# An attention and feed-forward layer on eight cores: the complex feed-forward product as three products of half depth, with the early loads and steps in another order

## The chip, the cores and the metric

The program runs on all 8 cores of one Trainium2 chip. Each core takes 2 of the 16 sequences and shares nothing with the others but the memory that the weights are read from. The metric is the device time of the slowest core in microseconds (us), the median of several runs.

## The reference, cut to what is computed

```python
x = x + layernorm(attn(layernorm(x)))      # x: 16 sequences x 2048 x 1024, f32
x = x + layernorm(ffn(layernorm(x)))
# attn: q = x@Wq (16 heads of 64), k, v = x@Wk, x@Wv (4 heads of 64), rotary, causal softmax, @Wo
# ffn: W_real, W_imag are 512x512, unfolded from G1, G2
x_real, x_imag = split(x, 2, axis=-1)
out_real = x_real @ W_real.T - x_imag @ W_imag.T + bias_real
out_imag = x_real @ W_imag.T + x_imag @ W_real.T + bias_imag
out = concatenate([out_real, out_imag], axis=-1)
```

## The kernel before, in words

A core works on 32 tiles of 128 rows (16 tiles for each of its two sequences). For one tile g the steps are these. `load` brings x, `st1`, `ag1`, `ep1` (VectorE) and `r1`, `n1`, `xb` (GpSimd) normalise it to bf16, and it is transposed (`xtd` by DMA; for the first three tiles `xp` by TensorE and `xc` by VectorE). Three jobs `qkv` of 8 matmuls each (128 deep, 512 columns) give v with k, and q in two halves; `rot` (VectorE) and `rotp` (GpSimd) apply the rotary factors. `sq` (ScalarE), `nt` (TensorE), `bmax`, `krun`, `bprod`, `cb` (VectorE) and `bsq` (GpSimd) work out the bound `cbias` that the exponentials subtract, so no exponential of a tile starts before its `cb`. Then come scores (`s`), exponentials (`exp`, ScalarE, one for two score banks of 512) and products with v (`av`): tile i of a sequence has 2(i+1) of the exponentials and 16(i+1) matmuls of 65 columns, so late tiles of a sequence carry most of the attention work. `rec` and `norm` divide, `ctd` transposes by DMA, two jobs `wo` of 8 matmuls project, `we`, `st2`, `x1` and `st3` (VectorE) normalise, add and take statistics, `x1b` (GpSimd) writes bf16, `x1d` transposes by DMA, two jobs `ffn` of 8 matmuls multiply with an 8 x 128-row weight that holds W_real and W_imag in both signs, and `fe`, `st4`, `x2` (VectorE), `y` (GpSimd) and `yo` finish the tile.

The order on each engine is fixed when the kernel is built. `plan` plays the steps through with assumed durations: each engine takes the first ready step by the number in `side` (low goes first), TensorE takes scores first, then products with v, then dense jobs, the most urgent first by tile number plus an offset (`w` for `wo`, `f` for `ffn`: a large offset lets these jobs fall behind). Every engine then executes its list in that order, so a step that waits holds up all that stands behind it on its engine.

TensorE has two modes here. Scores and most dense work are matmuls of 64 rows, two at a time on the two halves of the array (`d` in the plan's list, one time slot for up to two of them); transposes, products with v and some dense work take all 128 rows (`f` is one such dense matmul, also one slot). The plan counts a price for every change between the two modes (`PE_SWITCH`).

The bias of q, k, v and of the ffn sits in the last weight row: column 1023 of the normalised x is set to 1, and the true last row of the weight is subtracted from all others (`sub` for qkv, its row broadcast by the DMA `ctxt<-wlast`; `fsub` for the ffn). The ffn weights are built at the start: TensorE writes four banks for the real and four for the imaginary part, ScalarE and VectorE copy each bank twice, with its sign.

## Time and profile before

| | us |
|---|---|
| median of 3 runs | 833.89 (832.08 to 834.46) |
| the profiled execution | 835.77 |
| its span on the slowest core (core 3), from first to last instruction | 834.2 |
| spans of the eight cores | 824.5 to 834.2 |
| busy in that span: TensorE, VectorE, ScalarE, GpSimd | 758.1, 590.8, 621.6, 507.2 |

The profiled execution is one run; 1.6 us of it lie outside the span, and it is 1.9 us above the median. The page's line of granted clocks stands at 9 to 10 tenths nearly throughout and at 7 to 8 in the early slices. A busy share says little by itself here: the share of an engine has to be read stage by stage, against the number of exponentials and dense jobs in that stage.

### The profile page before, as it was taken

How to read it: one execution, taken by the hardware profiler on the slowest of the kernel's cores; microseconds unless marked ns; L12 is line 12 of the kernel's file. 1: busy time of each engine (PE TensorE's matmuls, PEld its weight loads, DVE VectorE, ACT ScalarE, POOL GpSimd, SP SyncE). 2: the span in 40 equal slices, each digit the busy share in tenths (PEclk: the TensorE clock that was granted, in tenths of full speed). 3: DMA queues.
4: the chain of work that ended last, by engine and by line, in shares of the span. 5: the costliest groups of instructions: out<-in, count | busy, mean ns of one | idle time of the engine just before them, and what ended most of it. 6: DMA issues, size and time to landing. Idle time of an engine off the chain costs nothing.

```text
span 834.2 us, 27243 instructions; the slowest of 8 cores (824.5 to 834.2 us)
## 1 busy us (share of the span) xinstructions
PE 758.1 (91%) x9173; PEld 413.5 (50%) x9173; DVE 590.8 (71%) x1352; ACT 621.6 (75%) x683; POOL 507.2 (61%) x752
## 2 busy tenths in 40 slices
...
GB/s 163 203 160 69 139 128 161 139 137 115 113 91 91 131 105 119 94 83 134 120 105 109 130 164 142 153 104 80 107 105 79 92 82 94 65 115 78 65 27 50
DMA packets 155782, 92.64 MB, mean 111 GB/s; under 512 B 138432, under 2 KB 141664, under 8 KB 155648
## 3 DMA queue, kind: packets, MB, share of 16 engines
...
q14 instruction: 57, 0.47, 0.2%
...
## 4 chain that ended last, share of the span: by engine, by line
PE 58%; issue 9%; DVE 9%; DMA 9%; POOL 8%; ACT 4%; SPq 2%; DVEq 0%; POOLq 0%; ACTq 0%
PE dn_ps L774 32%; PE dn_ps L903 12%; PE s_ps L881 12%; DMA xf<-x 5%; ACT e_s L1269 3%; POOL rot L1343 3%; DMA wqkv_s<-wqkv 2%; DVE st L947 2%; DVE x1f L1145 1%; POOL e_s L1351 1%; DVE pb L1054 1%; DMA ctxt<-ctxs 1%; POOL xb L1316 1%; PE dn_ps L864 1%; DVE pa L1052 1%
## 5 line engine op out<-in xcount | busy, mean ns | idle before, releaser
L1269 ACT ACTIVATE e_s<-s_ps,cbias 128x1024 bf16<-128x1024 f32 x544 | 566.3, 1117 | 107.4 <-PE s_ps L881 105.7
L774 PE MATMUL dn_ps<-wqkv_s,xt_s 64*128 64x512 bf16 (+1 forms) x1427 | 305.5, 385 | 16.6 <-DVE wqkv_s L963 13.4
L774 PE MATMUL dn_ps<-wo_s,ctxt 64*128 64x512 bf16 (+1 forms) x910 | 228.6, 382 | 2.0 <-DMA ctxt<-ctxs 0.7
L881 PE MATMUL s_ps<-qt_s,kt_s 64*128 64x512 bf16 x1088 | 211.2, 384 | 7.0 <-ACT e_s L1269 4.9
L774 PE MATMUL dn_ps<-wffn_s,x1t 64*128 64x512 bf16 (+1 forms) x960 | 211.0, 386 | 1.0 <-DVE x1f L1117 0.4
L903 PEld LDWEIGHTS dn_ps<-v_s,e_s 128*128 128x128 bf16 x4180 | 146.8, 98 | 82.9 <-issue 80.7
L903 PE MATMUL dn_ps<-v_s,e_s 128*128 128x65 bf16 x4180 | 171.8, 195 | 14.2 <-DVE pb L1054 3.9
L774 PEld LDWEIGHTS dn_ps<-wqkv_s,xt_s 64*128 64x128 bf16 (+1 forms) x1427 | 109.8, 96 | 87.7 <-issue 29.6
L1343 POOL TENSOR_TENSOR rot<-pa,pb 128x256 bf16<-128x256 f32 (+1 forms) x96 | 73.2, 763 | 74.2 <-DVE pb L1054 73.7
L1351 POOL TENSOR_SCALAR_AFFINE_SELECT e_s<-e_s 128x512 bf16<-128x512 bf16 x128 | 85.0, 688 | 49.3 <-ACT e_s L1269 49.3
L881 PEld LDWEIGHTS s_ps<-qt_s,kt_s 64*128 64x128 bf16 x1088 | 60.6, 93 | 89.9 <-issue 70.2
L774 PEld LDWEIGHTS dn_ps<-wo_s,ctxt 64*128 64x128 bf16 (+1 forms) x910 | 80.6, 95 | 45.0 <-issue 12.0
L774 PEld LDWEIGHTS dn_ps<-wffn_s,x1t 64*128 64x128 bf16 (+1 forms) x960 | 73.1, 96 | 49.9 <-issue 14.8
L947 DVE BATCH_NORM_STATS2 st<-x1f 128x6 f32<-128x512 f32 x128 | 85.5, 682 | 3.1
L1343 POOL TENSOR_TENSOR rot<-pb,pa 128x256 bf16<-128x256 f32 (+1 forms) x96 | 76.9, 801 | 0.0
L1172 DVE COPY fo<-dn_ps 128x512 f32<-128x512 f32 x62 | 42.3, 686 | 48.6 <-PE dn_ps L774 48.5
L1242 ACT ACTIVATE sqs<-rot 128x1024 bf16<-128x1024 bf16 x32 | 33.8, 1057 | 56.5 <-POOL rot L1343 56.5
L1052 DVE TENSOR_TENSOR pa<-dn_ps,cos_s 128x512 f32<-128x512 f32 (+1 forms) x91 | 53.8, 591 | 20.4 <-PE dn_ps L774 20.0
L1117 DVE TENSOR_TENSOR x1f<-dn_ps,bob 128x512 f32<-128x512 f32 x60 | 40.8, 681 | 27.4 <-PE dn_ps L774 26.9
L1145 DVE SCALAR_TENSOR_TENSOR x1f<-x1f,rs,xr 128x1024 f32<-128x1024 f32 x32 | 46.7, 1458 | 17.9 <-POOL rs L1374 17.9
L947 DVE BATCH_NORM_STATS2 st<-xf 128x6 f32<-128x512 f32 x64 | 42.5, 677 | 22.2 <-DMA xf<-x 22.0
L1388 POOL TENSOR_TENSOR rs<-ve,power 128x1 f32<-128x1 f32 x32 | 17.6, 550 | 61.3 <-DVE ve L950 61.0
...
## 6 DMA issues: line engine op xcount, KB each, us to landing
xf<-x SPq DMA_DIRECT2D x32, 512.0 KB, 5.0
xr<-x SPq DMA_DIRECT2D x32, 512.0 KB, 4.2
y<-x1f SPq DMA_DIRECT2D x31, 512.0 KB, 3.1
wqkv_s<-wqkv POOLq DMA_DIRECT2D x6, 512.0 KB, 21.6
wo_s<-wo POOLq DMA_DIRECT2D x2, 1024.0 KB, 23.6
bob<-bo POOLq DMA_DIRECT2D x1, 512.0 KB, 12.2
...
ctxt<-ctxs SPq DMA_TRANSPOSE x31, 3.4
```

The source lines that it names most:

```text
L774: mm = t.matmul(f32_of(job), src, w[rows, m * width + nb * 512:m * width + (nb + 1) * 512], start=start, stop=stop, tile_position=(at, 0))
L881: mm = t.matmul(ps[:, o + 512 * b:o + 512 * b + 512], ktv[rows, H, kv_slot(g, blk)], qt[g % QT_BUFS][rows, 4 * H * 128:(4 * H + 4) * 128], ...
L903: mm = t.matmul(ps[:, o + h * 65:o + (h + 1) * 65], esb[:, es + h * 128:es + (h + 1) * 128], vsb[:, at:at + 65], start=(idx == 0 and h == ...
L947: v.bn_stats(out=dst[:, 6 * nb:6 * nb + 6], in_=src[:, 512 * nb:512 * nb + 512]).then_inc(out_sem, 1)
L1052: v.tensor_tensor(out=bass.AP(pa[q % 3], 0, [[512, 128], [64, w], [2, 32], [1, 2]]), in0=src, in1=bass.AP(cost, i * 32, [[512, 128], [0, w ...
L1117: v.tensor_tensor(out=x1f[g % X1_BUFS][:, cs], in0=f32_of(("wo", g, nb)), in1=bob[:, cs], op=ALU.add).then_inc(v_we, 1)
L1145: v.scalar_tensor_tensor(out=x1f[g % X1_BUFS][:], in0=x1f[g % X1_BUFS][:], scalar=rs2[g % 2][:, 0:1], in1=xr[g % R_BUFS][:], op0=ALU.mult, ...
L1172: v.tensor_copy(out=fo[:, 512 * nb:512 * nb + 512], in_=f32_of(("ffn", g, nb))).then_inc(v_fe, 1)
L1242: a.activation(out=sqs[:], in_=rot[g % 2][:, 0:1024], func=AF.Square, accum_out=qkp[g % 2][:, 0:1]).then_inc(a_sq, 1)
L1269: a.activation(out=bass.AP(esb, ea, [[E_WIDTH, 128], [eb - ea, 2], [1, 512]]), in_=bass.AP(ps, o, [[2048, 128], [512, 2], [1, 512]]), func ...
L1343: op = p.tensor_tensor(out=out, in0=in0, in1=in1, op=ALU.subtract)
L1351: p.affine_select(out=esb[:, es:es + 512], in_=esb[:, es:es + 512], pattern=[[0, 4], [1, 128]], compare_op=ALU.is_ge, fill=zero, base=0, c ...
```

## The change

With x_real and x_imag a tile's halves, the ffn is now three products of depth 512: (x_real + x_imag) with W_real, x_real with (W_imag - W_real), and x_imag with -(W_real + W_imag), each in its sign and place. A sum job `("ffn", g, 0)` of 4 matmuls is shared: output real = job 0 + job 1, output imaginary = job 0 + job 2. Jobs 1 and 2 have 4 matmuls and one more of 64 rows that adds the bias (`brow` with rows of the unit matrix). GpSimd adds the halves (`xs`, after `x1b`), the DMA transpose takes 12 blocks in place of 8, VectorE copies job 0 to `fo` and adds jobs 1 and 2 to it. The last tile goes through TensorE's transposes (`x1p`, now also `x1q`) and VectorE copies (`x1c`, `x1e`), and its statistics read `fo` in place of the banks.

At the start, the last weight row of qkv comes as one row and is broadcast by three matmuls and three ScalarE copies; `fsub` is gone; the weights of the ffn are built by 4 copies and 8 VectorE combinations in place of 16 copies. The loads of `bo` and `wo` are issued by GpSimd ahead of `rotp(1,1)` in place of `rotp(0,0)`, `xr` of tile 0 waits for `cb(0)`, ten matmuls without use (`warm`) follow job `("qkv", 0, 1)`, `bmax`, `krun`, `bprod`, `cb` and `bsq` go before all else in the plan, its offsets are w=5.2 and f=7.2 (before 4.2 and 6.2), and its assumed loads and early matmuls are slower. Since the plan is played through again, all orders move.

```diff
-WARM = (4, 3, 34, 3)
+COLD = 48000
+WARM = (4, 3, 34, 3, 10)
-    kn = dict(look=500, early=1, full=1, q=0.0, w=4.2, f=6.2)
+    kn = dict(look=300, early=1, full=1, q=0.0, w=5.2, f=7.2)
-        "fe": ("DVE", 1, 600, 690, halves[:2 * LAST], lambda g, nb: (("ffn", g, nb), old("x2", g - 1))),
+        "fe": ("DVE", 1, 600, 690, [(g, nb) for g in G for nb in range(3)],
+               lambda g, nb: (("ffn", g, nb), ("fe", g, 0) if nb else old("x2", g - 1))),
-        "cb": ("DVE", 2, 110, 150, tiles,
+        "cb": ("DVE", -1, 110, 150, tiles,
-        "fsub": ("DVE", 6, 1160, 1250, [(k,) for k in range(4)], lambda k: (("st1", 2, 1),)),
+        "xs": ("POOL", 1, 620, 660, tiles, lambda g: (("x1b", g),)),
-        "xr": ("SP", 4, 420, 4000, tiles, lambda g: (("wqd", 2), old("x1", g - R_BUFS))),
+        "xr": ("SP", 4, 420, 4000, tiles, lambda g: (("cb", 0), old("x1", g - R_BUFS))),
-        done["wqd", nb] = 21000.0 + 6000.0 * nb
+        done["wqd", nb] = 21000.0 + 8500.0 * nb
-            tail = a_next == n_avs and not parked and lane[64] is None and (lane[0] is None or not lane[0][64])
+            tail = (a_next == n_avs or pos["qkv"] <= 3) and not parked and lane[64] is None and (lane[0] is None or not lane[0][64])
...
+                elif m == 8:
+                    rows = slice(0, 64)
+                    src, w = bass.AP(eyeb, 0, [[128, 64], [0, 128]]), brow[:, (nb - 1) * 512:nb * 512]
                 else:
+                    c = g % 2 * 12 + (8, 4, 0)[nb] + m
+                    src = x1t[rows, c * 128:(c + 1) * 128]
+                    w = wffn[rows, (4 * nb + m) * 512:(4 * nb + m + 1) * 512]
...
+                        v.tensor_tensor(out=fo[:, 512 * nb - 512:512 * nb], in0=f32_of(("ffn", g, nb)), in1=fo[:, 512:1024],
+                                        op=ALU.add).then_inc(v_fe, 1)
...
-            p.dma_start(out=ctxt[:, 0:1536], in_=bass.AP(wlast_t, 0, [[0, 128], [1, 1536]])).then_inc(s_wl, 16)
+            p.dma_start(out=ctxs[0][0:1, 0:1024], in_=bass.AP(wlast_t, 0, [[1536, 1], [1, 1024]])).then_inc(s_wl, 16)
+            p.dma_start(out=ctxs[1][0:1, 0:512], in_=bass.AP(wlast_t, 1024, [[1536, 1], [1, 512]])).then_inc(s_wl, 16)
...
-                if ev == ("rotp", 0, 0):
+                if ev == ("rotp", 1, 1):
                     p.dma_start(out=bob[:], in_=bass.AP(bo_t, 0, [[0, 128], [1, 1024]])).then_inc(s_bo, 16)
...
+                elif name == "xs":
+                    p.tensor_tensor(out=x1b[g % 2][:, 1024:1536], in0=x1b[g % 2][:, 0:512], in1=x1b[g % 2][:, 512:1024],
+                                    op=ALU.add).then_inc(g_xs, 1)
```

Counted in TensorE's two lists (a slot is one `f` or one `d`; a stretch is all that stands between the first score of its first tile and that of the tile after its last, the first row all before the first score of tile 1):

| tiles whose scores stand there | scores | dense slots before, after | groups of 4 products with v | changes of mode before, after |
|---|---|---|---|---|
| 0 | 2 | 106, 89 | 0, 4 | 17, 13 |
| 1 to 3 | 18 | 103, 136 | 35, 28 | 24, 14 |
| 4 to 15 | 252 | 749, 673 | 492, 506 | 196, 259 |
| 16 to 20 | 30 | 205, 199 | 77, 66 | 25, 37 |
| 21 to 30 | 210 | 539, 537 | 404, 403 | 176, 220 |
| 31 and the end | 32 | 100, 100 | 80, 81 | 38, 41 |
| all | 544 | 1802, 1734 | 1088, 1088 | 476, 584 |

Three places show what moved. First VectorE's start, from the first subtraction (`wqkv_s<-wqkv_s,ctxt`, three rows for one third of the weights) on; `st1<-xf0` are the statistics of tile 2, `pa0` and `pb0` the rotary step of tile 0. Before:

```order
L963 TENSOR_TENSOR wqkv_s<-wqkv_s,ctxt 127x512
L950 TENSOR_SCALAR ve<-mv11 128x1
L947 BN_STATS st1<-xf0 128x6
L1052 TENSOR_TENSOR pa0<-dn_ps,cos_s 128x256
L1054 TENSOR_TENSOR pb0<-dn_ps,sin_s 128x256
L1038 CAST v_s<-dn_ps 128x4x64
L984 COPY xt_s1<-dn_ps 128x1024
L963 TENSOR_TENSOR wqkv_s<-wqkv_s,ctxt 128x4x512
```

And in the changed kernel, the same stretch:

```order
L1015 TENSOR_TENSOR wqkv_s<-wqkv_s,ctxt 127x512
L1002 TENSOR_SCALAR ve<-mv11 128x1
L1025 COPY xt_s1<-dn_ps 128x1024
L1100 TENSOR_TENSOR pa0<-dn_ps,cos_s 128x256
L1102 TENSOR_TENSOR pb0<-dn_ps,sin_s 128x256
L1086 CAST v_s<-dn_ps 128x4x64
L1015 TENSOR_TENSOR wqkv_s<-wqkv_s,ctxt 128x4x512
L1015 TENSOR_TENSOR wqkv_s<-wqkv_s,ctxt 128x3x512
L1015 TENSOR_TENSOR wqkv_s<-wqkv_s,ctxt 127x512
L1052 COPY kt_s<-dn_ps 128x2x128
L999 BN_STATS st1<-xf0 128x6 x2
```

The statistics of tile 2, which wait for its load, stood ahead of the rotary step and of the second subtraction; now they stand behind both.

The second place is GpSimd's queue where the loads of `bo` and `wo` are issued. Before, behind the bf16 of tile 1 (`xb1`) and ahead of the first rotary step:

```order
L1306 DMA wffn_s<-bffn 1x16x64
L1316 TENSOR_SCALAR xb1<-xf1,rs11 128x1023
L1298 DMA bob<-bo 128x1024
L1300 DMA wo_s<-wo 128x4x1024 x2
L1343 TENSOR_TENSOR rot0<-pa0,pb0 128x4x32
```

And now, behind `xb` of tile 4, the first rotary step of tile 1 and the bound `bsq` of tile 0:

```order
L1363 TENSOR_SCALAR xb0<-xf0,rs10 128x1023
L1390 TENSOR_TENSOR rot1<-pa0,pb0 128x4x32
L1390 TENSOR_TENSOR rot1<-pb0,pa0 128x4x32
L1452 TENSOR_TENSOR bsq<-bprod,power 128x1
L1347 DMA bob<-bo 128x1024
L1349 DMA wo_s<-wo 128x4x1024 x2
L1390 TENSOR_TENSOR rot1<-pa1,pb1 128x8x32
```

These loads (`bo` and two halves of `wo`) move behind four more rotary steps and the `xb` of three more tiles, and `bsq` of tile 0 now stands ahead of all of tile 1's q.

The third place is TensorE's end, from the last products with v on (`wffn_s,x1t` ffn, `brow,eyeb` the bias, `wo_s,ctxt` the last tile's projection). Before:

```order
L903 MATMUL dn_ps<-v_s,e_s 128x65 x68
L855 MATMUL s_ps<-wo_s,eyeb 128x512 x4
L774 MATMUL dn_ps<-wffn_s,x1t 128x512 x10
L841 MATMUL dn_ps<-eyeb,ctxs1 128x128 x8
L855 MATMUL s_ps<-wo_s,eyeb 128x512 x3
L774 MATMUL dn_ps<-wffn_s,x1t 128x512 x5
L774 MATMUL dn_ps<-wo_s,ctxt 128x512 x16
L855 MATMUL s_ps<-wo_s,eyeb 128x512 x34
L849 MATMUL dn_ps<-eyeb,x1b1 128x128 x8
L855 MATMUL s_ps<-wo_s,eyeb 128x512 x3
L774 MATMUL dn_ps<-wffn_s,x1t 128x512 x16
```

And now:

```order
L877 MATMUL dn_ps<-eyeb,ctxs1 128x128 x8
L903 MATMUL s_ps<-eyeb 128x512 x3
L811 MATMUL dn_ps<-wffn_s,x1t 128x512 x4
L811 MATMUL dn_ps<-brow,eyeb 128x512
L811 MATMUL dn_ps<-wffn_s,x1t 128x512 x4
L811 MATMUL dn_ps<-brow,eyeb 128x512
L811 MATMUL dn_ps<-wo_s,ctxt 128x512 x16
L903 MATMUL s_ps<-eyeb 128x512 x34
L885 MATMUL dn_ps<-eyeb,x1b1 128x128 x8
L893 MATMUL dn_ps<-eyeb,x1b1 128x128 x4
L903 MATMUL s_ps<-eyeb 128x512 x3
```

Ten ffn slots in place of five stand ahead of the last tile's projection, and four more transposes ahead of its ffn, which then has 14 slots in place of 16.

## Rows read from the trace of the kernel before

**Rows 1.** Busy time by stretch: PE, PEld, DVE, ACT, POOL; then granted clock, DMA share, GB/s.
```profile
24.30:69.40 45.10, 31.98 (x203) 14.22 (x205) 33.56 (x65) 4.98 (x12) 28.91 (x38) 0.81 0.88 177
69.40:116.00 46.60, 42.61 (x421) 21.64 (x419) 35.75 (x95) 26.70 (x33) 34.46 (x53) 0.89 0.47 99
116.00:443.50 327.50, 311.53 (x3956) 171.40 (x3952) 235.01 (x550) 282.48 (x308) 209.97 (x314) 0.99 0.50 116
443.50:511.70 68.20, 65.75 (x778) 39.90 (x776) 63.98 (x164) 39.73 (x46) 57.16 (x86) 1.00 0.72 146
511.70:759.40 247.70, 239.07 (x3091) 130.13 (x3087) 173.33 (x389) 227.91 (x242) 142.47 (x215) 0.99 0.40 97
```
**Rows 2.** Instructions of ScalarE in order of time: start, duration, line, operation.
```profile
69.48 1.11 ACT L1269 ACTIVATE e_s<-s_ps,cbias 128x1024 bf16<-128x1024 f32 x1 [1.14 <-PE s_ps L881]
116.00 1.11 ACT L1269 ACTIVATE e_s<-s_ps,cbias 128x1024 bf16<-128x1024 f32 x1 [0.73 <-PE s_ps L881]
178.39 9.43 ACT L1269 ACTIVATE e_s<-s_ps,cbias 128x1024 bf16<-128x1024 f32 x9
```
**Rows 3.** The chain that ended last: start, duration, what.
```profile
460.16 1.73 PE dn_ps L774 x16
576.51 1.57 PE dn_ps L903 x48
```
**Rows 4.** Instructions of TensorE around one group of products with v.
```profile
583.98 0.40 PE L881 MATMUL s_ps<-qt_s,kt_s 64*128 64x512 bf16 x2
584.31 0.81 PE L903 MATMUL dn_ps<-v_s,e_s 128*128 128x65 bf16 x20
585.05 0.39 PE L881 MATMUL s_ps<-qt_s,kt_s 64*128 64x512 bf16 x2
```
**Rows 5.** Start of VectorE and of SyncE's issues; in brackets idle time before.
```profile
21.70 8.30 SPq L1464 DMA_DIRECT2D xf<-x  x2
...
29.34 0.69 DVE L947 BATCH_NORM_STATS2 st<-xf 128x6 f32<-128x512 f32 x1 [5.11 <-DMA xf<-x]
...
38.32 0.33 SPq L1471 DMA_DIRECT2D xr<-x  x1
```
**Rows 6.** Instructions of TensorE at the start and at the first projection.
```profile
24.31 3.57 PE L774 MATMUL dn_ps<-wqkv_s,xt_s 128*128 128x512 bf16 x8 [5.90 <-DVE wqkv_s L963]
43.28 4.13 PE L774 MATMUL dn_ps<-wqkv_s,xt_s 128*128 128x512 bf16 x20 [5.46 <-DVE wqkv_s L963]
85.87 3.35 PE L774 MATMUL dn_ps<-wo_s,ctxt 64*128 64x512 bf16 x14 [0.36 <-DMA ctxt<-ctxs]
```
**Rows 7.** DMA issues: queue, count, KB each, median us to landing.
```profile
wqkv_s<-wqkv POOLq DMA_DIRECT2D x6, 512.0 KB, 21.6
wo_s<-wo POOLq DMA_DIRECT2D x2, 1024.0 KB, 23.6
ctxt<-wlast POOLq DMA_DIRECT2D x1, 384.0 KB, 10.4
```
**Rows 8.** Busy time by stretch, as in rows 1, around the two early stretches at low clock.
```profile
32.00:48.00 16.00, 8.33 (x38) 2.94 (x38) 14.83 (x20) 0.00 (x0) 7.68 (x6) 0.57 1.05 206
80.00:92.00 12.00, 9.01 (x56) 5.06 (x58) 5.16 (x19) 5.79 (x12) 9.01 (x13) 0.57 0.70 134
```
**Rows 9.** Groups of instructions by line and shape: count, busy us, mean ns, idle before.
```profile
L1117 DVE TENSOR_TENSOR x1f<-dn_ps,bob 128x512 f32<-128x512 f32 x60 | 40.8, 681 | 27.4 <-PE dn_ps L774 26.9 <-issue 0.2
L1351 POOL TENSOR_SCALAR_AFFINE_SELECT e_s<-e_s 128x512 bf16<-128x512 bf16 x128 | 85.0, 688 | 49.3 <-ACT e_s L1269 49.3
L1343 POOL TENSOR_TENSOR rot<-pa,pb 128x256 bf16<-128x256 f32 x64 | 56.8, 888 | 57.4 <-DVE pb L1054 57.2
```
**Rows 10.** Instructions of all engines at the end, in order of time.
```profile
804.66 3.63 PE L774 MATMUL dn_ps<-wo_s,ctxt 128*128 128x512 bf16 x16
821.57 5.15 PE L774 MATMUL dn_ps<-wffn_s,x1t 128*128 128x512 bf16 x16
826.83 0.70 DVE L1180 BATCH_NORM_STATS2 st<-dn_ps 128x6 f32<-128x512 f32 x1 [1.03 <-PE dn_ps L774]
```

More of the change, by code:

```diff
@@ L170, in plan @@
         "ctd": ("SP", 0, 1200, DMA_TR, most, lambda g: (("norm", g, 3), old("wo", g - 2, 1))),
-        "x1d": ("SP", 0, 1200, DMA_TR, most, lambda g: (("x1b", g), ("fsub", 3), old("ffn", g - 2, 1))),
+        "x1d": ("SP", 0, 1200, DMA_TR, most, lambda g: (("xs", g),) + tuple(old("ffn", g - 2, nb) for nb in range(3))),
         "ktd": ("SP", 1, 1200, DMA_TR, [(g,) for g in range(PE_QK, NTILES)],
@@ L236, in job_inputs @@
             return (("ctd", g), old("yo", g - X1_BUFS), old("we", g - 1, nb))
-        return (("x1d", g), old("x2", g - 1), ("fsub", 3))
+        return (("x1d", g), old("x2", g - 1), ("x1e", g) if g == LAST else None)
     def ready(t, *keys):
@@ L246, in next_job @@
             return None
-        for what, n_half, off in (("qkv", 3, kn["q"]), ("wo", 2, kn["w"]), ("ffn", 2, kn["f"])):
+        for what, n_half, off in (("qkv", 3, kn["q"]), ("wo", 2, kn["w"]), ("ffn", 3, kn["f"])):
             n = pos[what]
@@ L260, in backlog @@
         n = 0
-        for what, n_half in (("qkv", 3), ("wo", 2), ("ffn", 2)):
+        for what, n_half in (("qkv", 3), ("wo", 2), ("ffn", 3)):
             g, nb = divmod(pos[what], n_half)
@@ L275, in soon @@
     def soon(t):
-        for what, n_half in (("qkv", 3), ("wo", 2), ("ffn", 2)):
+        for what, n_half in (("qkv", 3), ("wo", 2), ("ffn", 3)):
             g, nb = divmod(pos[what], n_half)
```

258 lines of the change are left out of this document (146 added, 112 removed).

## The prediction

> **What bounds the kernel now.** I cut the span at the first exponentials of tile 4, 16, 21 and 31 and read each stretch by itself. Between 116.0 and 443.5 us (tiles 4 to 15) TensorE is busy 311.5 of 327.5 us and ScalarE 282.5 [rows 1]. A busy TensorE need not be a full one, so I price its list. Sixteen half-depth matmuls of 512 columns take 1.73 us, so a slot of two takes 0.216 us, and so does a score; 48 products with v take 1.57 us, so a group of four takes 0.13 [rows 3]. A change of mode costs 0.1: the score at 583.98 should be through at 584.20 and the products start at 584.31; twenty of them end at 584.97 and the next score starts at 585.05 [rows 4]. With the table of the change, tiles 4 to 15 come to 749 x 0.216 + 252 x 0.216 + 492 x 0.13 + 196 x 0.105 + 6 for the norms = 307 us of the 327.5. ScalarE's floor there is 252 exponentials of 1.04 us (nine back to back took 9.43 [rows 2]) plus 14 pairs of squares of 1.9, about 288. So TensorE bounds this stretch, with ScalarE some 6% behind it. The same sum gives 237 of 247.7 us for tiles 21 to 30 (ScalarE: 210 x 1.04 + 15 = 233) and 65 of 68.2 us for tiles 16 to 20, where VectorE is busy 64.0 us and is the second bound [rows 1].
>
> The start is bound otherwise. The first exponential runs at 69.5 us [rows 2]; from 24.3 to there TensorE is busy 32.0 of 45.1 us at a granted clock of 0.81, and from 69.4 to 116.0 busy 42.6 of 46.6 at 0.89 [rows 1], although its list prices at only 26 + 35 us. The early losses are waits for weights, inputs and the bound of tile 0, and the slow clock behind them (0.57 in both 32 to 48 and 80 to 92 us [rows 8]).
>
> **The ffn on TensorE.** 32 tiles x 3 slots fewer would be 96 slots or 20.7 us. The table says 68: some bias matmuls and some half slots run alone. That is 14.7 us. But the list has 108 more changes of mode, 11.3 us at 0.105. The reason is that ScalarE is so close: where TensorE gets spare time the plan serves products with v in smaller groups. By stretch: tiles 4 to 15, -76 slots (-16.4), +63 changes (+6.6), +14 groups (+1.8): **-8.0 us**. Tiles 16 to 20: -6 slots, +12 changes, -11 groups: **-1.5**. Tiles 21 to 30: -2 slots, +44 changes: **+4.2**, since larger offsets push ffn jobs later. Tile 31: +3 changes, +1 group: **+0.4**. Tiles 4 to 15 would then need 299 us of TensorE and 286 of ScalarE, so TensorE stays the bound and the sum counts. What could be wrong is the price of the changes. If they all lie in time that TensorE would have waited anyway, they are free; the -4.9 of these stretches becomes about -15. The other end is double price: the changes are counted again, +12.7 on the -4.9, +8. I take the row's price.
>
> **VectorE and GpSimd in these stretches.** One job more per tile is one more pass over a bank: 0.68 us by the nearest row, an addition of a bank and an SBUF tile [rows 9], 22 us in all. In tiles 4 to 15 and 21 to 30 VectorE is busy 235 of 327 and 173 of 248 us [rows 1], so it is covered. In tiles 16 to 20 it has only 4 us of room; there three tiles' ffn in place of two pass, but 0.7 of a tile's projection fewer. I count nothing, with +4 as the other end. `xs` on GpSimd is not shown before. A bf16 pass over 512 elements with one input takes 0.69 us; the two-input step over 256 elements with stride takes 0.89 us, so twice that, 1.8, bounds it above [rows 9]. I take 0.7, nearer to the row of its own size and type. GpSimd is busy under 85% in each stretch of rows 1, so this costs nothing except at the end.
>
> The Trainium skill ("GPSIMD Engine Reference", section 3.1) puts a two-input elementwise operation on GpSimd at about 2.6 cycles per element, twice VectorE, and advises against such a placement. By its table (4497 ns for 2048 f32 elements) `xs` would be an estimated 1.1 us; the end would be 0.4 us later, and nothing else in the sum would move. No row here shows this form.
>
> **The transposes and the queue.** `x1d` moves 12 blocks in place of 8, and starts a `xs` later. The ffn of a tile runs several tiles after it, so I count nothing. SyncE's queue is held longer by each of them; the projection's `ctxt` and the `xt` transposes stand behind. Up to +2 in the range.
>
> **The start, step by step.** (a) The broadcast load of the last row (384 KB beside 512 KB for each of six weight loads [rows 7]) is gone. The thirds came at 21.7, about 29.7 and 38.3 us, as SyncE's issues that wait for them show [rows 5], some 8 us for 1 MB and what runs beside it; so each comes up to 3 us earlier. For the first third VectorE is not ready sooner than about 20.7 (its copies of ffn weights before are as long), so the first product starts near 23.3 in place of 24.31 [rows 6]. (b) VectorE idled 5.11 us for the load of tile 2 before the rotary step and the second subtraction [rows 5]; in the new order those stand ahead. Product end 27.9, rotary and copies 1.2, subtraction 2.6: second third on TensorE at 31.7, before 34.25. (c) The third follows at 31.7 + 3.6 + 1.4 (rotary) + 2.6 = 39.3 in place of 43.28 [rows 6], if its weights are there; the loads of `wo` no longer run beside them. The ten extra matmuls take 10 x 0.43 = 4.3 us at the slow clock, in exactly this wait, and the clock should be up when it ends. (d) The first exponential needs tile 0's `cb`. Product done 41.3, VectorE 1.4, GpSimd 1.7 with an `xb` ahead 1.2, squares 1.8, norms and the four small steps with their GpSimd step about 3, queueing 2 (estimate): 52. TensorE's list has some 30 matmuls between the norms (near 49) and the first score, 5 to 6 us: it starts at 54 to 55. I take the first exponential at **56 us**, 13 earlier. (e) That is not all gained. TensorE still has to do 136 slots instead of 103 in tiles 1 to 3: 40 us by the prices, in place of 35. And 12 of the 46.6 us between 69.4 and 116.0 passed at a clock of 0.57 with TensorE busy for 9.0 [rows 8]; similar waits will stay, now for `wo`. It is issued near 51 us and lands 20 to 27 us later by the median of 23.6 [rows 7], at 71 to 78, whereas its first matmul, at 85.9 before [rows 6], would stand near 67. I count 6 us of stall and clock for it. So tile 4 starts at 56 + 4 (rest of tile 0) + 40 + 6 = 106 in place of 116.0: **-10 us**. VectorE was busy 69 us between 24.3 and 116.0 [rows 1] and needs about as much again; from 23.3 on, with 10 to 14 us of idle time left, it gets there at 102 to 106, so it is a bound close behind. Ends: -15 with no stall, -3 if the first exponential moves but the tiles behind it do not.
>
> **The end.** Behind the last products with v ten ffn slots in place of five and a half stand ahead of the last projection at 804.66 [rows 10], and VectorE's extra additions run with them: +1.0. `xs`, four transposes and their copy come between the last `x1b` and the ffn; partly beside the first copy: +0.5. The ffn has 14 slots in place of 16, at the slow clock of the 5.15-us row [rows 10]: -0.6. Then the addition from the bank comes ahead of the last statistics at 826.83 [rows 10]: +0.7. Room for the rest 0.4: **+2**, between 0 and +4.
>
> **The sum.** -10 - 8.0 - 1.5 + 4.2 + 0.4 + 2 = **-12.9 us**. On the profiled execution's 835.8 us (span 834.2) that is 822.9; on the median of 833.9 it is 821.0.
>
> **Rivals.** (1) *The changes of mode are free*, because they fill waits for ScalarE. For it: ScalarE runs back to back over nine exponentials in places [rows 2], so TensorE does wait. Against it: my priced sum already gives 94% of the measured time with every change counted. The middle gives -15, the total is -23: 811. (2) *The start gives nothing lasting*: VectorE and GpSimd set the pace until tile 4, or the work put off comes back. For it: VectorE is busy 35.8 of 46.6 us there and TensorE's own list grows by 5 us. Against it: VectorE loses `fsub` and its 5.11-us wait. Start -1 to -3: 831. (3) *Slower: the weights of the projection come late.* They are asked for 23 us later than before and wanted some 19 us earlier. The static list holds everything behind the first `wo` matmul. If they land at 83 us (30 us behind their issue at 52; the median was 23.6 [rows 7]), TensorE stands still for 16 us, and the clock falls with it, as at 80 to 92 us [rows 8], where half of a stretch of 16 us would cost 8 more: 24 us in place of the 6 counted. The total is -12.9 + 18 = +5: 839. It decides where stall and slow clock together pass 19 us, at a landing near 80 us.
>
> **How the numbers follow.** Forecast case (start -6 to -14, middle as priced): 0.50, 815 to 827. Rival 1: 0.19, 806 to 815. Rival 2: 0.20, 827 to 834, a quarter of it within 0.3% of before, which is about what a measurement of this kernel can tell from no change. Rival 3: 0.11, 832 to 843, a fifth of it within 0.3%. So faster 0.50 + 0.19 + 0.15 = 0.84, same 0.07, slower 0.09. The range takes the forecast case, most of rival 1 and rival 2 up to 832: 809 to 832.
>
> **What would show it.** The first exponential at 53 to 60 us and tile 4's (the 21st) near 106: the start. About 53 more groups of products with v and ScalarE's share above 0.88 in tiles 4 to 15, with that stretch at 319 us: the middle. A wait of TensorE for `wo_s` near 70 us: rival 3. A stretch of tiles 16 to 20 above 70 us with VectorE busy throughout would show the added additions as a bound. The prediction is wrong if the stretches 4 to 15 and 21 to 30 together move by more than 12 us, or if the 21st exponential stands behind 113.

## The result, and the profile after

The changed kernel takes 849.3 us, the kernel before 833.4: a ratio of 1.0193 (95% interval 1.0159 to 1.0227). The prediction was 821 us, and faster. The profiled execution has a span of 848.7 us on the same core as before (834.2).

The changed kernel by stretch (times; busy PE, PEld, DVE, ACT, POOL; granted clock, DMA share, GB/s), cut as in [rows 1] at the first exponentials of tiles 0, 1, 4, 16, 21 and 31:

```profile
24.30:55.50 31.20, 21.55 (x129) 9.70 (x131) 20.75 (x42) 1.66 (x4) 17.98 (x24) 0.89 0.44 98
55.50:78.10 22.60, 13.08 (x89) 5.43 (x85) 10.21 (x29) 3.90 (x7) 12.63 (x21) 0.70 1.15 149
78.10:126.00 47.90, 42.41 (x456) 21.41 (x454) 35.67 (x98) 27.70 (x39) 39.35 (x59) 0.96 0.70 132
126.00:440.90 314.90, 301.35 (x3794) 163.44 (x3795) 226.08 (x534) 280.78 (x305) 212.07 (x309) 0.99 0.55 120
440.90:511.30 70.40, 65.59 (x717) 34.27 (x715) 64.34 (x163) 37.96 (x42) 56.47 (x81) 0.98 0.70 128
511.30:768.50 257.20, 245.67 (x3031) 132.42 (x3027) 180.28 (x407) 231.02 (x247) 159.27 (x236) 0.99 0.48 104
768.50:848.70 80.20, 62.41 (x589) 32.48 (x587) 44.94 (x86) 35.03 (x35) 32.18 (x43) 0.88 0.28 69
```

These are the times of core 3, the slowest. Beside [rows 1]: the first exponential comes 14 us earlier (55.5 for 69.5), where 13 were forecast. Then tile 0 alone fills 22.6 us, in which TensorE is busy for 13 and the DMA engines all the time. Tile 4 starts at 126.0 in place of 116.0: +10.0 where I had -10. Tiles 4 to 15 gain 12.6 us, tiles 16 to 20 lose 2.2, tiles 21 to 30 lose 9.5, tile 31 and the end lose 5.4. The sum is +14.5.

What stands in and just ahead of the 22.6 us, in order of time (start, duration, engine, line, operation, idle time before it and what ended it):

```profile
53.89 1.32 SPq L1531 DMA_TRANSPOSE xt_s<-xb  x1
54.39 0.64 POOL L1347 DMA_DIRECT2D bob<-bo  x1
55.03 1.53 POOL L1349 DMA_DIRECT2D wo_s<-wo  x2
55.52 1.11 ACT L1317 ACTIVATE e_s<-s_ps,cbias 128x1024 bf16<-128x1024 f32 x1 [5.18 <-PE s_ps L930]
69.76 1.04 PE L811 MATMUL dn_ps<-wqkv_s,xt_s 64*128 64x512 bf16 x4 [8.07 <-DMA xt_s<-xb]
72.19 2.20 SPq L1542 DMA_TRANSPOSE kt_s<-rot  x1
78.09 1.11 ACT L1317 ACTIVATE e_s<-s_ps,cbias 128x1024 bf16<-128x1024 f32 x1 [16.39 <-PE s_ps L930]
```

The DMA issues of the changed kernel between 40 and 90 us (queue, count, KB each, median us from issue to landing):

```profile
wo_s<-wo POOLq DMA_DIRECT2D x2, 1024.0 KB, 23.2
bob<-bo POOLq DMA_DIRECT2D x1, 512.0 KB, 15.1
xr<-x SPq DMA_DIRECT2D x1, 512.0 KB, 16.2
xt_s<-xb SPq DMA_TRANSPOSE x3, 11.5
kt_s<-rot SPq DMA_TRANSPOSE x2, 6.3
```

GpSimd asks for 2.5 MB at 54.4 to 56.6 us. TensorE never waits for these weights. It waits for a transpose of `xb` that is on its way beside them: those land 11.5 us behind their issue in this stretch, 3.7 over the whole run. While TensorE stands, the granted clock of the stretch is 0.70, so it spends part of it at 1.2 GHz. The Trainium skill ("DMA: Bandwidth & Descriptors", section "Issuing engines are not separate DMA queues") says that transfers started by different engines run on the same 16 DMA engines and interleave. The rows agree: a transpose issued by SyncE takes three times as long to land beside loads issued by GpSimd.

Other rows of the changed kernel, by line:

```profile
L1403 POOL TENSOR_TENSOR x1b<-x1b 128x512 bf16<-128x512 bf16 x32 | 36.8, 1151 | 0.9
L1225 DVE TENSOR_TENSOR fo<-dn_ps,fo 128x512 f32<-128x512 f32 x61 | 41.8, 685 | 28.1 <-PE dn_ps L811 27.1
```

The addition from a bank costs 0.685 us, as taken from [rows 9]. `xs` takes 1.15 us, not 0.7. The estimate from the Trainium skill ("GPSIMD Engine Reference", section 3.1) was 1.1, and here it was the better one.

### The profile page after: what moved, and what is told of

It is laid out like the page before. It is cut to its first block, busy times and chain, and to the rows that moved or that the text cites. A ratio compares the mean times of both kernels' runs of the same rounds, so it can differ in the third digit from the quotient of the medians.

```text
span 848.7 us, 26960 instructions; the slowest of 8 cores (834.8 to 848.7 us)
## 1 busy us (share of the span) xinstructions
PE 758.0 (89%) x8925; PEld 403.9 (48%) x8925; DVE 600.0 (71%) x1382; ACT 621.9 (73%) x680; POOL 541.9 (64%) x785
## 4 chain that ended last, share of the span: by engine, by line
PE 49%; issue 14%; POOL 13%; DMA 9%; DVE 9%; ACT 3%; SPq 1%; DVEq 0%; POOLq 0%; ACTq 0%
PE dn_ps L811 26%; PE dn_ps L953 11%; PE s_ps L930 10%; DMA xt_s<-xb 5%; POOL rot L1390 3%; DMA xf<-x 2%; ACT e_s L1317 2%; DVE st L999 2%; POOL e_s L1398 2%; POOL xb L1363 1%; POOL x1b L1403 1%; DMA ctxt<-ctxs 1%; POOL rs L1465 1%; DVE wqkv_s L1015 1%; DVE pb L1102 1%
## 5 line engine op out<-in xcount | busy, mean ns | idle before, releaser
L811 PE MATMUL dn_ps<-wqkv_s,xt_s 64*128 64x512 bf16 (+1 forms) x1401 | 290.3, 386 | 26.4 <-DMA xt_s<-xb 13.3
L811 PE MATMUL dn_ps<-wo_s,ctxt 64*128 64x512 bf16 (+1 forms) x915 | 235.0, 384 | 3.3 <-DMA ctxt<-ctxs 2.5
L953 PEld LDWEIGHTS dn_ps<-v_s,e_s 128*128 128x128 bf16 x4188 | 150.6, 98 | 103.5 <-issue 98.0
L953 PE MATMUL dn_ps<-v_s,e_s 128*128 128x65 bf16 x4188 | 181.3, 195 | 12.6 <-POOL e_s L1398 4.6
L811 PE MATMUL dn_ps<-wffn_s,x1t 64*128 64x512 bf16 (+1 forms) x657 | 153.0, 385 | 0.7 <-DVE x1f L1165 0.4
L811 PEld LDWEIGHTS dn_ps<-wqkv_s,xt_s 64*128 64x128 bf16 (+1 forms) x1401 | 104.4, 96 | 93.3 <-issue 40.4
L811 PEld LDWEIGHTS dn_ps<-wo_s,ctxt 64*128 64x128 bf16 (+1 forms) x915 | 78.5, 96 | 48.8 <-issue 16.4
L811 PEld LDWEIGHTS dn_ps<-wffn_s,x1t 64*128 64x128 bf16 (+1 forms) x657 | 49.4, 96 | 37.4 <-issue 15.3
L1225 DVE TENSOR_TENSOR fo<-dn_ps,fo 128x512 f32<-128x512 f32 x61 | 41.8, 685 | 28.1 <-PE dn_ps L811 27.1
L1102 DVE TENSOR_TENSOR pb<-dn_ps,sin_s 128x512 f32<-128x512 f32 (+1 forms) x91 | 53.6, 588 | 0.0
L1258 DVE SCALAR_TENSOR_TENSOR x1f<-fo,rs,x1f 128x1024 f32<-128x1024 f32 x31 | 43.3, 1396 | 13.6 <-POOL rs L1440 13.4
```

The costliest lines, as they stand in the source:

```text
L811: mm = t.matmul(f32_of(job), src, w, start=start, stop=stop, tile_position=(at, 0))
L953: mm = t.matmul(ps[:, o + h * 65:o + (h + 1) * 65], esb[:, es + h * 128:es + (h + 1) * 128], vsb[:, at:at + 65], start=(idx == 0 and h == ...
L1102: v.tensor_tensor(out=bass.AP(pb[q % 3], 0, [[512, 128], [64, w], [2, 32], [1, 2]]), in0=src, in1=bass.AP(sint, i * 32, [[512, 128], [0, w ...
L1225: v.tensor_tensor(out=fo[:, 512 * nb - 512:512 * nb], in0=f32_of(("ffn", g, nb)), in1=fo[:, 512:1024], op=ALU.add).then_inc(v_fe, 1)
L1258: v.scalar_tensor_tensor(out=x1f[g % X1_BUFS][:], in0=fo[:], scalar=rs4[g % 2][:, 0:1], in1=x1f[g % X1_BUFS][:], op0=ALU.mult, op1=ALU.add ...
```

## The experiments

Fifteen kernels ran, in four groups; each group shares its runs of the kernel before (833.5, 839.4, 834.2 and 835.0 us), so ratios are compared and not times. Two of the kernels, `fewer_slots` and `slots_and_side`, leave out matmuls that the result needs; they are there for their times alone. The table has, for the profiled execution of each, the median over the eight cores of the time of the first exponential of tiles 0 and 4 and of the stretches between, and how long the clock stood at 1.2 GHz between 115 and 750 us, from the trace's record of the granted clock (a stay at 1.2 GHz that begins there is counted whole).

| kernel | ratio to before (95%) | tile 0 | tile 4 | 4-15 | 16-20 | 21-30 | rest | us at 1.2 GHz |
|---|---|---|---|---|---|---|---|---|
| before | 1 | 69.2 | 116.0 | 324.6 | 68.6 | 246.5 | 71.3 | 0 |
| after | 1.0193 (1.0159-1.0227) | 55.9 | 125.6 | 314.9 | 69.2 | 255.2 | 77.5 | 3 |
| loads_early | 1.0000 (0.9982-1.0018) | 56.7 | 110.8 | 315.6 | 69.2 | 254.8 | 77.8 | 3 |
| before_loads_late | 1.0124 (1.0088-1.0160) | 84.8 | 130.7 | 324.2 | 69.3 | 246.6 | 70.7 | 2 |
| ffn_alone | 1.0189 (1.0148-1.0229) | 64.3 | 111.3 | 321.5 | 64.4 | 261.4 | 84.0 | 9 |
| start_alone | 1.0035 (1.0014-1.0056) | 60.5 | 112.1 | 325.9 | 74.5 | 248.8 | 68.0 | 9 |
| loads_early_old_offsets | 1.0214 (1.0179-1.0250) | 56.8 | 108.1 | 329.4 | 62.5 | 271.4 | 73.8 | 10 |
| f_offset_7 | 1.0240 (1.0195-1.0285) | 56.5 | 113.3 | 330.2 | 68.7 | 266.0 | 73.7 | 15 |
| offsets_54_76 | 1.0308 (1.0288-1.0328) | 57.5 | 111.8 | 329.1 | 75.0 | 252.9 | 82.2 | 14 |
| xs_priced | 0.9996 (0.9976-1.0017) | 56.8 | 112.1 | 324.3 | 70.0 | 252.2 | 74.8 | 7 |
| xs_priced_48_68 | 1.0020 (0.9999-1.0041) | 57.1 | 110.6 | 324.6 | 70.4 | 251.5 | 73.6 | 5 |
| xs_on_vector | 1.0091 (1.0062-1.0120) | 57.5 | 113.8 | 317.3 | 63.5 | 262.6 | 84.2 | 9 |
| fewer_slots | 1.0117 (1.0099-1.0135) | 70.0 | 116.8 | 327.1 | 69.3 | 250.9 | 72.6 | 12 |
| side_work | 1.0386 (1.0364-1.0407) | 69.4 | 115.8 | 344.5 | 72.3 | 254.8 | 74.1 | 15 |
| side_gpsimd | 1.0212 (1.0180-1.0244) | 69.5 | 115.8 | 337.7 | 71.0 | 249.7 | 72.6 | 10 |
| side_vector | 1.0136 (1.0107-1.0165) | 69.6 | 116.2 | 327.9 | 69.6 | 250.0 | 74.1 | 3 |
| slots_and_side | 1.0423 (1.0390-1.0456) | 69.8 | 116.2 | 341.9 | 73.0 | 256.9 | 74.5 | 14 |

### The place of the loads

```diff
-                if ev == ("rotp", 1, 1):
+                if ev == ("rotp", 0, 0):
                     p.dma_start(out=bob[:], ...
```

> The changed kernel with one line put back: GpSimd issues the loads of bob and wo_s at the first step of the rotary product of tile 0, as in the kernel before, instead of at the middle one of tile 1 (54.4 us in the trace of the changed kernel, 2.5 MB that land 15 to 23 us later, beside xt_s transposes that took 11.5 us in place of 3.7). Theory A (the loads fill the DMA engines just when the transposes of tiles 3 and 4 need them; TensorE waited 8.1 us for xt_s and ScalarE 16.4 us for the next scores): the 16.4-us wait falls under 4 us, the first exponential of tile 4 comes at 108 to 114 us instead of 126, and the time falls from 849 to 832 to 840. Rival B (VectorE and GpSimd bound the start, the extra additions and the sum on GpSimd set the pace, whoever loads what): the wait stays over 10 us, the time within 3 us of 849. Rival C (the loads now run beside the qkv weights and delay the first exponential as much as they gave): first exponential near 66 us instead of 55.5, time 845 to 850.

Theory A holds. The whole loss of the changed kernel is gone with one line: ratio 1.0000. The longest wait of ScalarE in that place is 5.5 us in place of 16.4 (I had expected under 4), tile 4 starts at 110.8, and every stretch behind it is as in the changed kernel. Rival C is out: beside the qkv weights the same loads delay the first exponential by 0.8 us (56.7 for 55.9), not by 10.

The same line in the kernel before, the other way round:

> The kernel before with only the loads of bob and wo_s moved to the middle rotary step of tile 1, the place that the changed kernel has for them. No other instruction moves. If a late place by itself costs what loads_early gave back (15 us): the xt_s and kt_s transposes near 57 to 63 us wait for the DMA engines, the first exponential of tile 4 comes at 126 to 131 instead of 116, the time is 843 to 850. If the old start is slow enough to hide it (its first exponential comes only at 69 us): 833 to 837. Should wo itself be late (first wanted at 85.9 us): a wait of TensorE for wo_s, some 3 to 6 us.

Here nothing else moves, so the price is clean: tile 0 and tile 4 both start 15 us later and every later stretch is as before. Waits of ScalarE and of TensorE between 56 and 90 us in this kernel (engine, line, what for; us, times, longest):

```profile
ACT sqs L1242 <- PE s_ps L864: 15.8, 1, 15.8
PE dn_ps L774 <- DMA xt_s<-xb: 15.7, 1, 15.7
```

Its loads on GpSimd's queue:

```profile
57.02 0.64 POOL L1298 DMA_DIRECT2D bob<-bo  x1
57.66 1.53 POOL L1300 DMA_DIRECT2D wo_s<-wo  x2
```

No wait for `wo_s` shows. It is the transpose again. (The 15 us at tile 4 are 12.5 in the span of the slowest core, 846.7 for 834.2, and 10 in the time beside the kernel before of the same group, which takes 839.4 us; where the rest goes was not followed.)

### The two halves of the change

> The three products of half depth alone: the changed kernel with the order and the loads of the start as before (priorities of bmax, krun, bprod, cb and bsq, the doubled price of slots before 48 us, the ten extra matmuls, the merged slots allowed only at the end, arrival times in the plan, the wait of xr, the place of bob and wo_s). By the trace of the changed kernel the middle and the end give -12.6 + 2.2 + 9.5 + 5.4 = +4.5 us, so if nothing else counts: 836 to 840 against 833.4 before. By my prediction's terms (-8.0 - 1.5 + 4.2 + 0.4 + 2 = -2.9, and nothing from the start): 829 to 832. If part of the 12.6 us of tiles 4 to 15 was only the making up of work that the late start had put off: 840 to 848.

> The other half: the kernel before, its ffn in two products of full depth with fsub and the broadcast load of the last row, with the new order of the start (priorities, doubled price of slots, ten extra matmuls, merged slots, arrival times, the wait of xr), and bob and wo_s loaded at the old place. If a first exponential some 10 us earlier is kept to the end, as I predicted: 822 to 826. If the start gives nothing lasting (VectorE and GpSimd have the same list up to tile 4, and the middle is bound by TensorE's sum of work): 831 to 835.

Both come out slower than any case that I had named: 849 us by its ratio where the slowest case was 840 to 848, and 836.4 where it was 831 to 835. The new ffn with the old order of the start (and the planner's new offsets) is 1.9% slower, not 0.3% faster: tiles 21 to 30 take 15 us more and the rest 13, while tiles 4 to 15 gain only 3. The new start alone makes tile 4 start 4 us earlier and is 0.35% slower at the end: its tiles 16 to 20 take 6 us more. What is won ahead of tile 4 isn't carried to the end. Neither run isolates its half, since the planner makes new lists for all engines each time: these are prices of a change with its order.

### The planner's numbers

```diff
-    kn = dict(look=300, early=1, full=1, q=0.0, w=5.2, f=7.2)
+    kn = dict(look=500, early=1, full=1, q=0.0, w=4.2, f=6.2)   # loads_early_old_offsets
+    kn = dict(look=300, early=1, full=1, q=0.0, w=5.2, f=7.0)   # f_offset_7
+    kn = dict(look=300, early=1, full=1, q=0.0, w=5.4, f=7.6)   # offsets_54_76
```

> As loads_early, and the three numbers of the planner put back too (look 500, w 4.2, f 6.2 in place of 300, 5.2, 7.2). If the larger offsets cost what stretches 16 to 20, 21 to 30 and the end lost (+2.2, +9.5 and +5.4 us in the changed kernel): some 8 to 12 us below loads_early, near 826. If the offsets were chosen for the new ffn and pay in tiles 4 to 15 (which gained 12.6 us): 3 to 8 us above loads_early, with the stretch of tiles 4 to 15 at 320 us or more. My prediction only holds larger offsets responsible for ffn jobs in tiles 21 to 30, worth 4 us.

> loads_early with the offset of ffn jobs f at 7.0 in place of 7.2. The table of slots hardly changes (1741 in place of 1734 in all), changes of mode fall from 584 to 544, and 32 in place of 44 slots stand behind the last score. By my way of counting (0.216 us a slot, 0.105 a change) tiles 4 to 30 price the same (592.7 for 592.3 us) and the end is 3 us shorter: 830 to 832. If the place where a job stands in the list matters more than the count (as loads_early_old_offsets, whose list prices at +4.7 us and took +17.4, suggests), the time can come out anywhere, and most likely above: 838 to 845.

> loads_early (1.0000 of before) with the offsets w 5.4 and f 7.6 in place of 5.2 and 7.2: 530 changes of mode in place of 584, as many slots behind the last score (44). By the count: -5.7 us, ratio 0.993. If a new order is a draw: 1.00 to 1.03. Together with xs_priced_48_68 and f_offset_7 this shows how far one kernel moves when only two numbers of its planner do.

I had blamed the larger offsets for the loss in tiles 21 to 30. With the old ones that stretch takes 271.4 us in place of 254.8 and the kernel 2.1% more than before: putting the old ones back does not take the loss away, it adds to it. And the count of slots and changes doesn't rank these kernels. `offsets_54_76` has 54 changes fewer than `loads_early` and is 3.1% slower; `f_offset_7` has 40 fewer and is 2.4% slower.

```diff
-        "xs": ("POOL", 1, 620, 660, tiles, ...
+        "xs": ("POOL", 1, 1110, 1150, tiles, ...      # xs_priced; xs_priced_48_68 also has w=4.8, f=6.8
+        "xs": ("DVE", 2, 340, 420, tiles, ...         # xs_on_vector, and the instruction moved to VectorE
```

> loads_early (834.2 us) with one number of the planner changed: it prices xs at 1110 and 1150 ns, which is what the trace measured (1151), in place of 620 and 660. The order of the work changes with it (slots and changes of mode in tiles 4 to 30: 1426 and 519 in place of 1409 and 516). Theory A (the longer waits ahead of products and slots in the static order come from steps that take longer on the chip than in the plan, xs above all): TensorE's waits shrink, tiles 21 to 30 fall from 255 us to 250 or less, the time to 826 to 831. Theory B (xs is covered, and the prices of the list decide): the priced list is 4 us longer, the time 836 to 840.

> xs_priced (0.9996 of before) with the offsets w 4.8 and f 6.8 in place of 5.2 and 7.2, another order of the same work: 552 changes of mode in place of 588, and 35 in place of 44 slots behind the last score. By the count: -3.8 us for the changes and -2 for the tail, ratio 0.993. If a new order is a draw (f_offset_7 took 18 us more than its neighbour, against the count): 1.00 to 1.02.

> loads_early with the sum of the x halves (xs) on VectorE in place of GpSimd, priced by the planner at 340 and 420 ns; the order of the work changes with it (1414 slots and 522 changes in tiles 4 to 30, 52 in place of 44 slots behind the last score). If GpSimd's 37 us of xs matter (GpSimd is busy 50 of 56 us in tiles 1 to 3): tiles 1 to 3 fall from 54 to 51 us and the time to 828 to 832. If they are covered: the list prices 1.7 us longer and the tail 1 to 2 longer, so 836 to 838. The step itself I expect at 0.35 to 0.45 us on VectorE.

An honest price for `xs` brings tiles 21 to 30 down by 2.6 us, to 252.2, and costs 9 in tiles 4 to 15. By ratio nothing changes (0.9996), so both theories miss and neither is decided by it. `xs_priced_48_68` has 36 changes fewer, which the count prices at 0.7% less, and stays where it was (1.0020). On VectorE `xs` takes between 0.41 and 1.26 us (median 0.48), and the kernel is 0.9% slower. None of the orders that I tried beats the kernel before.

### The terms of the sum, one by one in the old order

`fewer_slots` leaves out 98 slots of TensorE in the kernel before; `side_work` adds one pass of VectorE and one sum of GpSimd per tile to the kernel before, as long as those of the new ffn. Both keep every list in its order. The pass is a second copy out of a bank, which gives the bank back 0.69 us later (in the new ffn the third pass belongs to a third job); the sum is read by nobody, but the transpose of `x1b` waits for it. `side_gpsimd` and `side_vector` have one of the two each, `slots_and_side` has all.

```diff
+                if 4 <= tile < LAST and name in ("d", "f") and spare(ev):   # at most 6 ffn slots a tile
+                    continue
```
```diff
+                    p.wait_ge(g_x1b, g + 1)
+                    p.tensor_tensor(out=halves_sum[:], in0=x1b[g % 2][:, 0:512], in1=x1b[g % 2][:, 512:1024],
+                                    op=ALU.add).then_inc(g_xs, 1)
...
+                    if nb == 0:
+                        v.tensor_copy(out=fo[:, 0:512], in_=f32_of(("ffn", g, nb))).then_inc(v_fx, 1)
```

> The kernel before with 98 slots of its ffn left out (47 in tiles 4 to 15, 9 in 16 to 20, 42 in 21 to 30: slots whose one or two halves are ffn, and neither the first nor the last of a job), everything else in the same order; the ffn sums are incomplete. TensorE's list is 98 x 0.216 = 21.2 us shorter, about what three products of half depth save in matmuls, with no addition, no xs, no change of mode and no new order. If TensorE's slots bound these stretches one for one: 21 us less, 812, that is 0.975 of before. If the gaps are taken by other waits (ScalarE, banks, loads, as the static order meets them): 5 to 10 us less, 0.988 to 0.994, and then a new ffn with dearer side work could not pay. My prediction's way of counting says 0.975.

> The kernel before with the side work of the new ffn alone: one more pass of VectorE over a bank per tile (the first half copied twice, before the bank is given back), and the sum of the two halves of x1b on GpSimd, for which the transpose of x1b waits; TensorE's list is as before. If it is covered, as I predicted (at most +4): 833 to 837, ratio 1.000 to 1.004. If VectorE and GpSimd already sit close behind (the sum takes 1.15 us instead of 0.7, and a bank comes free 0.7 us later): 5 to 15 us more, ratio 1.006 to 1.018, mostly in tiles 1 to 3, 16 to 20 and behind the last score.

> side_work (1.0386 of before, +32 us) with its GpSimd half alone: the sum of the two halves of x1b (1.20 us each, 38 us in all) and the transpose of x1b waiting for it. My prediction costed xs at nothing outside the end. If the sum delays GpSimd's short steps (masks of e_s, scales, bsq) that release the bound of a tile or products with v: 15 us or more of the 32, ratio 1.018 or more. If it is the lighter half: 1.000 to 1.010.

> side_work with its VectorE half alone: the first half of each ffn copied twice (0.69 us each, 21 us in all), its bank given back that much later. If a bank that comes free later holds up TensorE's next job (two banks for jobs at a time in the static order): 15 us or more, ratio 1.018 or more. If it is the lighter half: 1.000 to 1.010. If both halves hit the same gaps, the two ratios add up to more than side_work's.

> fewer_slots (+9 us) and side_work (+32 us) in one kernel: the work of the new ffn (21 us of TensorE less, one pass of VectorE and the sum on GpSimd more) in the old order, its sums incomplete. If the gaps of the one are filled by the other's delays: +20 to +32, ratio 1.024 to 1.038. If they add: +41, 1.049. Only below 1.02 would the saved slots give back part of what the side work costs, as my prediction counted.

These are the runs that overturn my costing. 21 us less work for TensorE (98 slots at 0.216) makes the kernel 1.2% *slower*. 37 us of GpSimd (32 sums of 1.15), on an engine that is busy 61% of the time, cost 2.1% (18 us); 21 us of VectorE cost 1.4% (11 us). Saved slots give nothing back when the side work is there: 1.0423 with them, 1.0386 without.

Saved slots give nothing back without it either. On core 3 tile 30 starts at 725.7 us in `fewer_slots` and at 725.6 in the kernel before, although at least 92 of the 98 slots are gone by then. Tiles 24 to 29 take as long as before, each within 0.1 us by the median of the cores; ScalarE's idle time in these six is 9.8 of 160 us before and 9.7 after (mean of the cores). So TensorE's list does not set the pace there. That ScalarE does would fit, and was not tried. Of all tiles 4 to 30 on the eight cores, those that spend no time at 1.2 GHz (190 of 216) lose 1.6 us a core in sum; the 26 others lose 6.7, and they have 13.2 us at 1.2 GHz, which cost at most half of it, 6.6.

The place with the largest loss shows how the clock comes in (tile 30 took 38.2 us on core 3, 33.8 before). `fewer_slots` by stretch, columns as above:

```profile
725.00:730.00 5.00, 5.00 (x93) 3.35 (x91) 4.50 (x15) 4.21 (x5) 3.09 (x7) 1.00 0.25 96
730.00:735.00 5.00, 3.04 (x25) 1.27 (x23) 3.88 (x6) 4.91 (x5) 4.37 (x6) 0.97 0.88 85
735.00:740.00 5.00, 4.53 (x30) 1.98 (x32) 2.57 (x3) 2.23 (x2) 0.07 (x1) 0.50 0.66 219
740.00:745.00 5.00, 5.00 (x54) 2.20 (x50) 1.80 (x5) 3.61 (x4) 1.00 (x3) 0.85 0.04 14
```

and its instruction behind the longest wait there:

```profile
735.47 0.58 PE L774 MATMUL dn_ps<-wo_s,ctxt 64*128 64x512 bf16 x1 [1.82 <-DMA ctxt<-ctxs]
```

Without the slots TensorE comes to the next projection early and waits 1.8 us, until 735.5, for the transpose of the context. The clock falls to 1.2 GHz during this wait, at 734.7, and stays there to 741.5. The 6.8 us at half speed cost up to 3.4 of the 4.4 that the tile loses. In the kernel before, the matching stretch has no such fall:

```profile
727.00:732.00 5.00, 5.00 (x81) 3.04 (x79) 4.47 (x10) 4.21 (x5) 5.00 (x8) 1.00 0.14 22
732.00:737.00 5.00, 4.66 (x50) 2.21 (x50) 3.52 (x7) 4.46 (x5) 2.37 (x5) 1.00 0.81 191
```

The last column of the table goes the same way for the whole run, but roughly: the kernel before has no time at 1.2 GHz between 115 and 750 us on six of eight cores, and the kernels that lost 1% or more behind tile 4 have 3 to 15 us. The order is loose: `loads_early` and `start_alone` both lose 0.9% there, with 3 and 9 us, and `side_vector` loses 1.5% with 3. And in `side_work` half of what tiles 4 to 30 lose (15 of 31 us, mean of the cores) falls on tiles that never leave 2.4 GHz. So the low clock is large enough to account for the loss of `fewer_slots`, and only for a part of the others.

Why a step on an engine with room costs more than nothing, ahead of and in tile 12 of `side_gpsimd` (core 3), followed through four engines:

```profile
293.04 1.15 POOL L1438 TENSOR_TENSOR halves_sum<-x1b 128x512 bf16<-128x512 bf16 x1
...
299.31 0.35 SPq L1528 DMA_DIRECT2D y<-x1f  x1
299.85 1.79 SPq L1483 DMA_TRANSPOSE xt_s<-xb  x1
...
305.55 1.21 POOL L1318 TENSOR_SCALAR xb<-xf,rs 128x1023 bf16<-128x1023 f32 x1 [3.28 <-DMA xt_s<-xb]
...
308.39 1.28 DVE L1147 SCALAR_TENSOR_TENSOR x1f<-x1f,rs,xr 128x1024 f32<-128x1024 f32 x1 [2.80 <-POOL rs L1376]
...
314.21 2.80 PE L905 MATMUL dn_ps<-v_s,e_s 128*128 128x65 bf16 x48 [2.51 <-DVE ctxs L1106]
```

and the same steps in the kernel before:

```profile
289.42 0.35 SPq L1523 DMA_DIRECT2D y<-x1f  x1
289.96 1.37 SPq L1478 DMA_TRANSPOSE xt_s<-xb  x1
...
294.09 1.21 POOL L1316 TENSOR_SCALAR xb<-xf,rs 128x1023 bf16<-128x1023 f32 x1 [0.95 <-DMA xt_s<-xb]
...
296.93 1.28 DVE L1145 SCALAR_TENSOR_TENSOR x1f<-x1f,rs,xr 128x1024 f32<-128x1024 f32 x1 [0.26 <-POOL rs L1374]
```

The sum pushes GpSimd's list back by 1.15 us. The store of `y` waits for GpSimd, and the transpose of `xb` stands behind it in SyncE's queue. The transpose also lands 5.7 us behind its issue in place of 4.1, and GpSimd waits 3.28 us for it (0.95 before). VectorE then waits 2.80 us for GpSimd (0.26 before), and TensorE 2.51 us for VectorE; the same products followed without a wait before. GpSimd and VectorE have room here; but each engine has a fixed list, and the delay goes round.

## Why the prediction was wrong, point by point

**The first exponential at 56 us:** the number came out (55.5; median 55.9), the steps to it did not. I had the three thirds of tile 0's qkv start at 23.3, 31.7 and 39.3 us. They started at 24.5, 33.8 and 42.7; in the kernel before at 24.3, 34.3 and 43.3. So steps (a) to (c), worth 4 us by my sum, gave 0.6:

```profile
24.52 2.72 PE L811 MATMUL dn_ps<-wqkv_s,xt_s 128*128 128x512 bf16 x6 [7.45 <-DVE wqkv_s L1015]
33.77 3.57 PE L811 MATMUL dn_ps<-wqkv_s,xt_s 128*128 128x512 bf16 x8 [0.78 <-DVE wqkv_s L1015]
42.72 4.15 PE L811 MATMUL dn_ps<-wqkv_s,xt_s 128*128 128x512 bf16 x26 [2.21 <-DVE wqkv_s L1015]
```

What followed was shorter than I had it, 12.8 us in place of 16.7 from the last third to the exponential. The two misses cancel, which is luck. The gain lies behind the last third, in the bound of tile 0: its norms stand at 50.7 us in place of 55.5, and from there to the exponential it takes 4.8 us in place of 14.0. The norms, before and after:

```profile
55.49 0.43 PE L864 MATMUL s_ps<-eyef,qkp 128*128 128x128 f32 x2
50.70 0.40 PE L913 MATMUL s_ps<-eyef,qkp 128*128 128x128 f32 x2 [0.37 <-ACT sqs L1294]
```

**Step (e), tile 4 at 106 us:** wrong, and the largest miss. I counted 6 us for `wo` and made a late landing of `wo_s` the rival. The weights weren't late for anyone. What failed is that the load was priced by who waits for it, and not by what it shares the DMA engines with. `before_loads_late` measures 15 us for the place alone. With it put right, tile 4 starts at 110.8, 5 us ahead of before and not 10: tiles 0 to 3 took 54 us in place of my 50. This step is the 2% by which the kernel is slower. It isn't the whole miss: `loads_early` is still 13 us above the forecast of 821. By the medians 5 of them lie ahead of tile 4, 2 in tiles 16 to 20, 4 in 21 to 30 and 4 in the rest; tiles 4 to 15 came out 1 better.

**"TensorE stays the bound and the sum counts":** wrong in the old order, the only one where it was tried. I took 307 us of priced work in 327.5 for a bound. `fewer_slots` takes 21 us out of that work, and the tiles that stay at full clock don't get shorter.

**A change of mode costs 0.105 us, free in no case:** the price is right for TensorE's own time, and whether the kernel's time pays it is not shown. The Trainium skill ("TensorEngine Tiling (Array Packing)", section "Key Properties") says that a change of tiling mode drains TensorE. The rows agree, and give its price here. In the trace of the kernel before (core 3), the stays in products with v between tile 4 and 31 each cost 0.20 us (median of 187) above their matmuls, so 0.10 a change. With all waits they cost 54 us, and 233 of them 67 in `loads_early`: +13, where I had 11.3. But since slots taken out gave no time back, a change put in need not cost any.

**Tiles 4 to 15, -8.0:** the size came out (-9.0 by the median of `loads_early`), by luck. My sum was slots less changes, with the side work at nothing. Alone in the old order, fewer slots cost 1.2% and the side work 3.9%. So the gain must come with the new order of the whole list, which the count doesn't show: `f_offset_7` has a like count (592.7 for 592.3 us priced) and takes 15 us more in this stretch.

**Tiles 16 to 20, -1.5, and 21 to 30, +4.2:** measured +0.6 and +8.3 in `loads_early`. In the trace of core 3 the stays of TensorE in its other mode took 8 us more there (30 for 22): 110 in place of 88, some 4 us at 0.20 each, and longer waits at them. That larger offsets are the cause is not borne out by `loads_early_old_offsets`. The stretches 4 to 15 and 21 to 30 together moved by 3 us in the changed kernel, so my own condition of 12 wasn't met; the other, a 21st exponential behind 113, was, with 126.0.

**VectorE and GpSimd are covered:** wrong in the old order. A busy share under 85% does not hide a step by itself in a list where every step has its place. `side_work` measures 1.0386 where "covered" meant 1.000 to 1.004. How much of it the new order hides isn't known.

**The end, +2.4 with tile 31:** measured +6.5. From the last exponential to the end it takes 40.3 us in place of 36.3, so 4 are in the tail and 2.5 in tile 31. The cause was not tried alone.

**Rivals.** The 849 us are slower than rival 3 and by another mechanism in the same place. Rival 1 was priced too high: with all 122 changes of its four stretches free, the -4.9 becomes -17.7 and not "about -15", which gives 808. No run gave such a gain; whether the changes filled waits is open, as said above. Rival 2, that the start gives nothing lasting, is the nearest to what `start_alone` and `loads_early` show.

Open: why the new order gains 9 us in tiles 4 to 15 and gives it back in 21 to 31. What sets the pace of the middle, if it isn't TensorE's list, is open too. Six orders of the same work spread over 3.1% without a count that ranks them; waits and low clock go along with the larger losses, but what starts them was followed in two places only.
